# Numerators of tiles 0 and 1 moved to VectorE, W1's halves exchanged, and the first two steps of a fused token mixer, linear attention and ternary feed-forward kernel rearranged

## The diff under test

Numerators 0 and 1 are computed by VectorE, right behind the scan that they need, with the same operation; the other 19 stay on GpSimd. The parts of W1 are scaled, made ternary and transposed in the sequence 2, 3, 0, 1, so its second half is first; the groups 4 to 7 of the transpositions come behind the output product of tile 0, as do VectorE's ternary passes of W1's last two parts. On ScalarE the evacuations of W2's groups 0 to 3 move from the prologue into the first step, W2's scaling comes ahead of W1's last evacuations, and further pieces change places. On GpSimd the deviations (variance to reciprocal square root) of tiles 0 and 1 come earlier, and the last coefficient products of tile 5 go from the end of the first step to behind deviation1 of tile 3 in step 1. The first step of every engine but SyncE is put in another order.

```diff
--- before.py
+++ after.py
@@ -264,6 +264,11 @@
             for s in range(18, TILES + 1):
                 step(s, s % 2, False)
 
+        def part_of(i, j):
+
+            k = j if i else (j + 2) % 4
+            return (w1_raw, w2_raw)[i][:, 2048 * k:2048 * (k + 1)]
+
         def is_static(v):
             return isinstance(v, int)
 
@@ -474,6 +479,8 @@
                 if has(s, 2):
                     deviation1(s + 2)
                 if rows and (not is_static(s) or 0 < s <= ROW_TILES - POOL_LEAD):
+                    if is_static(s) and s == 1:
+                        coef_products(5, 1)
                     coef_sum(s + POOL_LEAD - 1, half, 1)
                 if more:
                     powers(s + POOL_LEAD, 1 - half, 0)
@@ -505,16 +512,14 @@
                 powers(4, 0, 1)
                 coefs(4, 0, 0)
                 rstd(0, ve3, ve3_ready, rstd3, rstd3_ready)
-                numerator(1)
                 coefs(4, 0, 1)
                 powers(5, 1, 0)
+                deviation2(1)
                 powers(5, 1, 1)
-                deviation2(1)
                 coefs(5, 1, 0)
                 pool.wait_ge(xc_ready, 1)
                 pool.wait_ge(b2_in, 16)
                 add_b2(0)
-                coef_products(5, 1)
 
             pool.wait_ge(first_operands, 1)
             powers(1, 1, 0)
@@ -528,12 +533,11 @@
             powers(2, 0, 1)
             pool.wait_ge(w_abs_done, 8)
             coefs(2, 0, 0)
+            deviation1(1)
             coefs(2, 0, 1)
+            deviation2(0)
             powers(3, 1, 0)
-            numerator(0)
-            deviation1(1)
             powers(3, 1, 1)
-            deviation2(0)
             coefs(3, 1, 0)
             coefs(3, 1, 1)
             all_steps(pool, step, first_step)
@@ -562,7 +566,7 @@
 
                 if j == 0:
                     act.wait_ge(w_scale_ready, i + 1)
-                part = (w1_raw, w2_raw)[i][:, 2048 * j:2048 * (j + 1)]
+                part = part_of(i, j)
                 nc.scalar.activation(part, part, ACT.Identity, bias=round_up, scale=w_scale[:, i:i + 1]
                                      ).then_inc(w_scaled, 1)
 
@@ -570,7 +574,8 @@
 
                 act.wait_ge(wT_done, 8 * i + n + 1)
                 if i == 0:
-                    dst = w1T[:, :, 2 * n * P:2 * (n + 1) * P].rearrange("p k (f n) -> p f k n", f=2)
+                    g = (n + 4) % 8
+                    dst = w1T[:, :, 2 * g * P:2 * (g + 1) * P].rearrange("p k (f n) -> p f k n", f=2)
                     src = ps_f_bf16[n % 2].rearrange("p (f k n) -> p f k n", f=2, k=DC)
                 else:
                     dst = w2T[:, 8 * (n % 2):8 * (n % 2) + 8, (n // 2) * P:(n // 2 + 1) * P]
@@ -707,21 +712,28 @@
 
             def first_step():
                 exps(1, (0,))
+                w_evacuate(1, 0)
+                w_evacuate(1, 1)
+                spread_vector(b1_bc, b1, FF, b1_in)
+                z1_out(0)
+                w_evacuate(1, 2)
+                w_evacuate(1, 3)
+                spread_vector(gamma_bc, gamma, FF, gamma_in)
                 w_evacuate(1, 4)
+                exps(1, (1,))
                 w_evacuate(1, 5)
                 spread_vector(beta_bc, beta, FF, beta_in)
-                exps(1, (1,))
                 w_evacuate(1, 6)
                 norm1_apply(2, 0)
                 gelu(0, 0)
                 w_evacuate(1, 7)
                 spread_vector(b2_bc, b2, D, b2_in)
                 gelu(0, 1)
-                rows_out(3)
+                xT_out(2)
                 square3_of(0)
-                xT_out(2)
                 nc.scalar.activation(exp_unused, eps, ACT.Exp)
                 den_out(1)
+                rows_out(3)
                 carry(1)
                 z3_in(0)
                 norm2_apply(1, 1)
@@ -751,29 +763,22 @@
             rows_out(1)
             w_evacuate(0, 2)
             w_evacuate(0, 3)
+            exps(0, (1,))
             w_rescale(1, 0)
-            exps(0, (1,))
             w_rescale(1, 1)
+            den_out(0)
+            w_rescale(1, 2)
+            carry(0)
+            nc.scalar.activation(ident_half, ident[:, :], ACT.Copy).then_inc(ident_ready, 1)
+            w_rescale(1, 3)
+            norm1_apply(1, 1)
             w_evacuate(0, 4)
             w_evacuate(0, 5)
-            den_out(0)
+            xT_out(1)
+            norm2_apply(0, 0)
+            rows_out(2)
             w_evacuate(0, 6)
             w_evacuate(0, 7)
-            carry(0)
-            norm1_apply(1, 1)
-            w_rescale(1, 2)
-            nc.scalar.activation(ident_half, ident[:, :], ACT.Copy).then_inc(ident_ready, 1)
-            w_rescale(1, 3)
-            rows_out(2)
-            xT_out(1)
-            norm2_apply(0, 0)
-            w_evacuate(1, 0)
-            w_evacuate(1, 1)
-            spread_vector(b1_bc, b1, FF, b1_in)
-            w_evacuate(1, 2)
-            w_evacuate(1, 3)
-            spread_vector(gamma_bc, gamma, FF, gamma_in)
-            z1_out(0)
             all_steps(act, step, first_step)
 
 
@@ -962,6 +967,12 @@
                 V.tensor_scalar(den_inv, ps_k[:, 0:HEADS], DEN_EPS, None, MAX).then_inc(den_clipped, 1)
                 dve.wait_ge(den_clipped, t + 1)
                 V.reciprocal(den_inv, den_inv).then_inc(dinv_ready, 1)
+
+            def numerator_here(t):
+
+                dve.wait_ge(scanned, 2 * t + 2)
+                dve.wait_ge(qs_ready, t + 1)
+                V.tensor_tensor(by_seg(eqk[:, 0, :]), by_seg(eqk[:, 0, :]), scan_out[0], MULT).then_inc(num_ready, 1)
 
             def divide(t):
                 dve.wait_ge(spread_done, t + 1)
@@ -1076,21 +1087,23 @@
                     scale1(s + 1)
 
             def first_step():
+                ternary(1, 2)
                 ternary(1, 3)
-                norm1(2, 0)
                 key_map(1)
                 bias1(0, 0)
                 running_sum(1, 1)
                 query_map(1)
                 query_sum(1)
+                norm1(2, 0)
                 bias1(0, 1)
                 key_value(1)
                 mean3(0)
                 norm3(0)
                 invert(1)
                 running_sum(1, 0)
+                numerator_here(1)
+                divide(1)
                 affine3(0)
-                divide(1)
                 largest3(0)
                 scale3(0)
                 residual1(1, 1)
@@ -1117,17 +1130,18 @@
 
             key_map(0)
             scale_of(1)
-            ternary(0, 2)
             running_sum(0, 1)
-            ternary(0, 3)
             query_map(0)
             query_sum(0)
             key_value(0)
             invert(0)
             running_sum(0, 0)
+            numerator_here(0)
+            divide(0)
             norm1(1, 1)
-            divide(0)
-            for j in range(3):
+            for j in range(2, 4):
+                ternary(0, j)
+            for j in range(2):
                 ternary(1, j)
             residual1(0, 0)
             norm2(0, 0)
@@ -1180,7 +1194,7 @@
                     else:
                         pe.wait_ge(coef_ready, 1)
                     for a in range(8):
-                        c = 8 * n + a
+                        c = 8 * (n if i else (n + 4) % 8) + a
                         ins = nc.tensor.transpose(bank[:, a * P:(a + 1) * P], raw[:, c * P:(c + 1) * P],
                                                   ident_bf16)
                     ins.then_inc(wT_done, 1)
@@ -1350,18 +1364,19 @@
                     project(s + 2, "q", range(0, 2))
 
             def first_step():
+                project(1, "k")
                 w_transpose(1, range(0, 2))
-                project(1, "k")
-                w_transpose(1, range(2, 5))
                 transpose_z1(0)
+                w_transpose(1, range(2, 4))
                 project(1, "q", range(0, 2))
                 first_product(0, (0, 1))
+                w_transpose(1, range(4, 5))
+                project(1, "q", range(2, DC))
                 w_transpose(1, range(5, 6))
-                project(1, "q", range(2, DC))
+                first_product(0, (2, 3))
                 w_transpose(1, range(6, 7))
-                first_product(0, (2, 3))
+                project(1, "v")
                 w_transpose(1, range(7, 8))
-                project(1, "v")
                 rows_mm(3, 1)
                 transpose_xn(2)
                 head_sums(1)
@@ -1383,14 +1398,14 @@
             rows_mm(1, 1)
             w_transpose(0, range(2, 4))
             project(0, "q")
-            w_transpose(0, range(4, 6))
             project(0, "v")
             head_sums(0)
-            w_transpose(0, range(6, 8))
             spread(0)
             output_product(0)
+            w_transpose(0, range(4, 6))
+            transpose_xn(1)
             rows_mm(2, 0)
-            transpose_xn(1)
+            w_transpose(0, range(6, 8))
             all_steps(pe, step, first_step)
```

## The program it belongs to

```python
V = exp(dA_log[:, :, None] * l); h = 2.0 * einsum('chn,hnl->chl', Ct, V).real   # (8, 256, 512)
h = concatenate([h, txt], axis=1)                                               # (8, 333, 512)
# attention on layernorm(h), 16 heads
q, k, v = split(x @ w_qkv, 3); q, k = elu(q) + 1, elu(k) + 1
running_kv, running_ksum = decay_scan(k * v), decay_scan(k)                     # along the 333 tokens
den = clip(sum(q * running_ksum, axis=-1), 1e-6, None)
h = h + (q * running_kv / den) @ w_out
# feed-forward on layernorm(h), F = 2048
wq = clip(round(w / mean(abs(w))), -1, 1) * mean(abs(w))                        # for w1 and w2
u = gelu(bitlinear(layernorm(h), w1, b1))                                       # activations rounded to 8 bits
h = h + bitlinear(layernorm(u) * gamma + beta, w2, b2)
```

## The kernel as it stood

| | |
|---|---|
| time, median of 3 (lowest, highest) | 684.02 us (683.82, 684.75) |
| the profiled execution: time, span | 684.81 us, 683.1 us |
| mean granted TensorE clock | 0.939 |
| TensorE busy | 576.8 us, 84% |
| VectorE busy | 511.7 us, 75% |
| ScalarE busy | 421.5 us, 62% |
| GpSimd busy | 351.0 us, 51% |

### Its profile

One profiled execution on the slowest core, in us unless ns is written; L12 is line 12 of the kernel. 1 busy time (PEld: TensorE's weight loads), 2 busy tenths in 40 slices (PEclk: granted clock), 3 DMA queues, 4 the chain that ended last, 5 costly groups with the idle time before them and its releaser, 6 DMA issues. The chain is left out here.

```text
span 683.1 us, 12856 instructions
## 1 busy us (share of the span) xinstructions
PE 576.8 (84%) x4760; PEld 439.3 (64%) x4800; DVE 511.7 (75%) x758; ACT 421.5 (62%) x547; POOL 351.0 (51%) x383
## 2 busy tenths in 40 slices
PE   2137569779999999999999999999999999999443
PEld 2127448657786776777777868867767767766211
DVE  5989736755778778787787788788787787887652
ACT  1496547534757658557657576676577577566542
POOL 1074979995866867769669667222222123122110
PEclk9557979998999999999999999999999999999776
DMA  6962016001111111011111111110100100100000
GB/s 215 406 246 72 16 22 212 22 11 32 32 32 33 32 30 32 15 31 31 31 31 31 31 32 33 32 32 17 32 16 17 32 15 15 31 16 0 17 15 12
DMA packets 29554, 34.28 MB, mean 50 GB/s; under 512 B 18020, under 2 KB 19428, under 8 KB 28620
## 3 DMA queue, kind: packets, MB, share of 16 engines
q1 hardware_dynamic: 28940, 30.37, 14.7%
q10 hardware_dynamic: 576, 3.41, 1.5%
HBM read 24.07 MB, written 10.96 MB: 51 GB/s over the span
## 5 line engine op out<-in xcount | busy, mean ns | idle before, releaser
L1249 PEld LDWEIGHTS bank_qk<-xT,wqkv_sb 128*128 128x128 f32 x1344 | 157.0, 194 | 10.2 <-issue 10.2
L1249 PE MATMUL bank_qk<-xT,wqkv_sb 128*128 128x128 f32 x1344 | 160.4, 278 | 0.8 <-ACT xT L592 0.8
L648 ACT ACTIVATE arena<-arena,small 128x1024 f32<-128x1024 f32 x42 | 49.9, 1234 | 98.8 <-DVE small L1033 98.8
L402 POOL TENSOR_TENSOR kprod<-tab 128x512 f32 (+1 forms) x60 | 65.5, 1106 | 49.7 <-DVE w1T L908 32.6
L1308 PE MATMUL bank<-wout_sb,arena 128*128 128x512 f32 x168 | 77.5, 605 | 14.2 <-DVE arena L970 14.2
L1249 PE MATMUL bank<-xT,wqkv_sb 128*128 128x128 f32 x672 | 84.2, 280 | 2.1 <-ACT xT L592 2.1
L1263 PE MATMUL bank<-w2T,arena 128*128 128x512 bf16 x303 | 78.4, 390 | 9.0 <-ACT arena L634 7.7
L452 POOL TENSOR_TENSOR small<-small 128x1 f32<-128x1 f32 x63 | 36.0, 572 | 95.6 <-DVE small L1015 92.4
L1279 PE MATMUL bank_pair<-w1T,arena 128*128 128x512 bf16 x329 | 80.3, 384 | 2.2 <-DVE arena L1000 1.8
L1249 PEld LDWEIGHTS bank<-xT,wqkv_sb 128*128 128x128 f32 x672 | 78.9, 193 | 2.2 <-ACT xT L592 2.2
L1000 DVE SCALAR_TENSOR_TENSOR arena<-bank_pair,small,arena 128x1024 f32<-128x1024 f32 x42 | 53.7, 1280 | 29.4 <-PE bank_pair L1279 29.4
(11 more groups left out here) (159 smaller groups left out, 1072.8 us busy)
## 6 DMA issues: line engine op xcount, KB each, us to landing
h_sb<-token_rows SPq DMA_DIRECT2D x21, 256.0 KB
out_dram<-arena SPq DMA_DIRECT2D x20, 256.0 KB
arena<-in_L_ffn_w_dram SPq DMA_DIRECT2D x1, 4096.0 KB, 17.8
arena<-in_L_ffn_w_dram SPq DMA_DIRECT2D x2, 2048.0 KB, 14.9
token_rows<-kst SPq DMA_DIRECT2D x16, 256.0 KB, 2.6
wqkv_sb<-in_L_attn_w_qkv_dram SPq DMA_DIRECT2D x1, 3072.0 KB, 24.9
token_rows<-in_txt_dram SPq DMA_DIRECT2D x1, 1232.0 KB
w1T<-in_x_dram SPq DMA_DIRECT2D x1, 1024.0 KB, 5.6
```

The costliest lines, as they stand in the source:

```text
L402: nc.gpsimd.tensor_tensor(prod[i], factors[i][0], factors[i][1], MULT).then_inc(low_prod, 1)
L648: nc.scalar.activation(part, part, ACT.Identity, bias=half_up, scale=sc3).then_inc(z3_ready, 1)
L1249: ins = nc.tensor.matmul(bank[:, f * P:(f + 1) * P], wqkv_sb[:, k, w0 + f * P:w0 + (f + 1) * P], xT[:, k, :], start=(k == 0), stop=(k == D ...
```

## Forecast, written ahead of the run

From 80 to 150 us it took engines waiting for GpSimd's ordered work, not TensorE, as the bound. Gains of 8.7 us, less 1 and about 1 us, were put at 6.5 us net: 677.5 us, range 673.5 to 682.0 us.

## Measured

The edit saved 0.92% of the run time.

The kernel takes 677.31 us, median of 4 runs (676.57 to 677.83), against 684.38 us of the kernel before beside it: a ratio of 0.9908, 95% interval 0.9886 to 0.9931, that is 0.9% or 7.1 us faster. The profiled execution has a time of 677.83 us and a span of 676.1 us, where the one before had 683.1 us; the mean granted TensorE clock is 0.939 in both.

A forecast was written before the change was run, and what follows sets the result against it.

The forecast's parts named there:

- VectorE's wait of 9.15 us for numerator 0 goes, and only part of the 13 us at the output product is kept: Around 80 us: with numerator 0 on VectorE, the first output product starts at about 78 instead of 91.4 us, partly kept.
- The numerators leave GpSimd's line, 2.3 us: GpSimd ahead of tile 3's normalisation: two numerators at 1.17 us each leave its work, a kept gain of 2.3 us.
- GpSimd's wait for tile 0's second statistics goes, 2.77 us: GpSimd ahead of tile 3's normalisation: its wait for the second normalisation's statistics disappears, a kept gain of 2.77 us.
- The coefficient products leave the line ahead of tile 3's normalisation, 3.6 us: GpSimd: tile 5's two coefficient products, 2.05 and 1.51 us, go behind deviation 1 of tile 3, a gain of 3.6 us.
- Against the gain, a new wait of about 1 us where deviation 2 of tile 0 comes early: GpSimd: deviation 2 of tile 0 now comes ahead of tile 3's powers, a new wait estimated at 1 us.
- Against it, about 1 us from the products coming back ahead of the numerator of tile 2: GpSimd: the moved coefficient products come back ahead of numerator 2, a loss of about 1 us felt.
- The later steps pass the gain on: After the changed stretch: the later steps, bound by TensorE, should pass on the net gain of 6.5 us.
- The prediction's own terms: GpSimd's line from 80 to 150 us: gains of 2.3, 2.77 and 3.6 us, sum 8.7; losses of 1 and about 1 us.
- The 2 us that it set against the gain: GpSimd: a new wait at deviation 2 of tile 0, 1 us, and coefficient products ahead of numerator 2, about 1 us.

## Afterwards

### Why the prediction was right

The main cause of the 7.1 us (684.38 to 677.31 us) is that GpSimd's ordered line of work got shorter ahead of the two things that step 1 needs from it: the values with which ScalarE normalises tile 3 (deviation 1 of tile 3, from variance to reciprocal square root and shift) and the numerator of tile 2, which VectorE's divide of tile 2 needs. Tile 3's normalisation starts at 144.44 instead of 151.84 us, the divide of tile 2 at 155.03 instead of 162.23 us, and the span ends 7.0 us earlier. Three edits to the kernel before that touch only GpSimd's line and give VectorE the two numerators (the numerators moved, tile 5's coefficient products behind tile 3's statistics, deviation 1 of tile 1 ahead of tile 2's second coefficients) took 677.09 us, ratio 0.9909 (0.9895 to 0.9922), the same ratio as the whole change (0.9908, 0.9886 to 0.9931). The rest of it, W1's halves and the reordered evacuations among it, brings nothing beyond that which timed runs can tell.

- *VectorE's wait of 9.15 us for numerator 0 goes, and only part of the 13 us at the output product is kept.* Right. The product of tile 0 starts 12.8 us earlier (78.58 instead of 91.42 us) and 7 us are left at the end. With W1's last parts ahead of it again, the product started 4.3 us later and the time was 677.76 us (0.9904 to 0.9933 of before), so those 4.3 us were not passed on.
- *The numerators leave GpSimd's line, 2.3 us.* Right as work, and too small as an effect. With both back on GpSimd in the changed kernel it took 679.95 us, 2.6 us more, and tile 3's normalisation was 3.8 us later in the trace: VectorE then reached tile 1's first statistics later, and GpSimd waited 1.76 us for them. Moved alone on the kernel before they took the median from 683.38 to 679.16 us, 4.2 us, and the divide of tile 2 came 5.4 us earlier in the trace. Of those, 3.9 us are tile 3's normalisation (2.3 us of numerators, 0.9 us of deviation 1 of tile 3, whose last instruction took 0.26 instead of 1.19 us, 0.4 us of an earlier start, and 0.3 us in smaller parts), and 1.6 us are TensorE's part behind it: VectorE's second bias of tile 1 followed that normalisation by 6.9 instead of 8.5 us.
- *GpSimd's wait for tile 0's second statistics goes, 2.77 us.* Right for the whole change (0.17 us left). It does not go by itself with the numerators: in the kernel before with the numerators on VectorE it was still 2.77 us. What removes it is deviation 1 of tile 1 ahead of tile 2's second coefficients (with that edit added the wait was gone, and ScalarE's normalisation of tile 1 started at 85.76 instead of 93.72 us), since ScalarE's normalisation of tile 1, W2's scaling behind it and VectorE's statistics had all stood behind that.
- *The coefficient products leave the line ahead of tile 3's normalisation, 3.6 us.* Right for that deadline: with them back in their old place in the changed kernel, tile 3's normalisation is 2.8 us later and the time is 679.61 us. But they stay ahead of the numerator of tile 2, so they gain nothing where that one is the later deadline: moved on the kernel before, together with the numerators, they took 679.16 us to 678.46 us, which those runs do not tell apart, and the divide of tile 2 waited 3.31 us for its numerator.
- *Against the gain, a new wait of about 1 us where deviation 2 of tile 0 comes early.* Wrong: in the changed kernel VectorE had its statistics ready at 87.0 us, GpSimd asked at 88.3 us, and the wait was 0.17 us.
- *Against it, about 1 us from the products coming back ahead of the numerator of tile 2.* Wrong: the products stood ahead of that numerator before as well, so nothing came back. What bounds the gain there is the slack of this numerator, the time from its end to the divide of tile 2, 3.1 us before and 0.1 us after. Its own move of 4.2 us plus 3.1 us of slack is 7.3 us, and the divide moved by 7.2 us.
- *The later steps pass the gain on.* Right: the divide of tile 2 is 7.2 us earlier, the divide of the last tile 7.7 us (624.6 instead of 632.3 us).

The mechanism, GpSimd's line ahead of tile 3's normalisation, was right, and that the number of 677.5 us came so close is in part luck. The prediction's own terms, 8.7 us less 1 and 1 us, make 6.7 us, where it wrote 6.5. In the traces tile 3's normalisation came 7.4 us earlier by another sum: 5.9 us of work left GpSimd's line, its idle time fell by 3.1 us, its stretch began 0.5 us earlier and deviation 1 of tile 3 took 0.9 us less, 10.4 us in all; and 3.0 us came back, because instructions that stayed on GpSimd took longer. The prediction had no term for those 3.0 us. The 2 us that it set against the gain, for two causes that did not occur, stood in for two of them, and the rest was more than covered by the 1.4 us of the start and the shorter deviation, which it did not have either.

TensorE's clock is a further term that it did not have. After the wait for tile 3's normalisation TensorE runs slower in both kernels. Busy times of 10 us stretches, before:

```profile
150.00:160.00 10.00, 7.20 (x28) 5.37 (x29) 2.17 (x4) 5.05 (x8) 9.33 (x9) 0.66 0.13 26
```

the changed kernel, and the kernel before with the three edits:

```profile
140.00:150.00 10.00, 7.73 (x38) 5.24 (x37) 6.12 (x7) 5.88 (x10) 9.24 (x10) 0.80 0.13 26
```

```profile
140.00:150.00 10.00, 9.95 (x122) 7.38 (x122) 8.19 (x10) 6.59 (x10) 9.26 (x9) 1.00 0.13 28
150.00:160.00 10.00, 8.85 (x47) 5.77 (x47) 5.82 (x10) 6.19 (x10) 7.22 (x7) 1.00 0.12 28
```

The third number from the end is the granted clock. TensorE's waits for tile 3's normalised rows, in the kernel before and in the changed one:

```profile
152.80 1.08 PE L1141 MATMUL bank<-ident,xn 128*128 128x128 f32 x4 [4.06 <-ACT xn L616]
145.40 0.63 PE L1155 MATMUL bank<-ident,xn 128*128 128x128 f32 x4 [2.27 <-ACT xn L621]
```

In both kernels the granted clock was at its lower level for a part of the stretch behind that wait, and its mean is 0.66 and 0.80; with the three edits the rows came while TensorE was still at work, and it kept 1.00. With the coefficient products put back TensorE waited 6.14 us, and the granted clock was 0.50 from 145 to 150 us. From the normalisation to VectorE's second bias of tile 1 the three edits took 6.5 us, the changed kernel 8.4 us, but with the three edits the divide of tile 2 then waited 2.27 us for its numerator all the same. So neither order has all that is to be had here.

### What to carry to other kernels

An engine that is busy without a gap and serves several others is a line: what counts is how much of its work stands ahead of each result that another engine waits for, and of a wait that is removed elsewhere only that much is kept by which this line gets shorter. Moving an item behind one deadline helps nothing if it still stands ahead of the next one, so list the deadlines with their slacks (here 0 us for tile 3's normalisation and 3.1 us for the numerator of tile 2) before adding up terms. Work that is taken off the line does not shorten it by its own length: here 5.9 us left it and its busy time fell by 2.9 us. When a large rearrangement brings a gain, try its few edits on the bottleneck's order alone: here three of them brought the same ratio.

### What the hardware showed that was not expected

GpSimd's tiny instructions stretched while VectorE was at work on large ones. The last instruction of a deviation (L452), on one value per partition, has a median of 0.27 us; in the changed kernel it took 1.06 us at 83.64 us, and the one ahead of it (L457, median 0.55 us) took 2.18 us, while VectorE went through the four ternary passes of W1's last two and W2's first two parts (79.34 to 84.57 us):

```profile
79.34 5.23 DVE L925 TENSOR_SCALAR arena<-arena 128x2048 f32<-128x2048 f32 x4
80.03 1.17 POOL L446 TENSOR_TENSOR small<-small 128x1 f32<-128x1 f32 x1
81.29 2.18 POOL L457 TENSOR_TENSOR small<-small 128x1 f32<-128x1 f32 x1
83.64 1.06 POOL L452 TENSOR_SCALAR small<-small 128x1 f32<-128x1 f32 x1 [0.17 <-POOL small L457]
```

VectorE's passes ended at 81.16, 82.30, 83.44 and 84.57 us, and GpSimd's three instructions at 81.20, 83.47 and 84.70 us, each within 0.13 us behind one of them. So the first deviation of tile 1 took 4.7 us, where tile 0's second one took 1.25 us at 88.33 us: the place of a shared engine's short work against another's long work can cost more than the work itself. The Trainium skill, in "SBUF — State Buffer", section "SBUF: two separate sides", says that VectorE and GpSimd share one pair of SBUF ports, and that a GpSimd instruction, or a VectorE instruction in a mode that uses both ports or (against a GpSimd one that reads SBUF) with two inputs in SBUF, holds the pair for its whole length while the other engine's blocks. The trace agrees with it in these rows by the ends of the instructions; no run separates this from another cause. VectorE's scans, with two inputs in SBUF, took 1.27 us at the least and 2.15 us at 69.28 us, beside GpSimd's work on tile 2's operands.

A numerator took 1.17 to 1.20 us on GpSimd, and on VectorE 0.69 us for tile 1 and 1.38 us for tile 0, beside GpSimd's products. The Trainium skill, in "GPSIMD Engine Reference", section "Elementwise — side-by-side cycle accounting", measures a `tensor_tensor` addition of 2048 fp32 elements at 1.96 times VectorE's time on GpSimd; here, at 512 elements, 1.17 against 0.69 us is a factor of 1.7.
